# Where SyncE issues the next mask tiles: at the end of a head, or in its middle

**Profile.** One profiled execution on the slowest core, in us unless ns is written; L12 is line 12 of the kernel. 1 busy time (PEld: TensorE's weight loads), 2 busy tenths in 40 slices (PEclk: granted clock), 3 DMA queues, 4 the chain that ended last, 5 costly groups with the idle time before them and its releaser, 6 DMA issues. The chain is left out here.

```text
span 1638.8 us, 55135 instructions
## 1 busy us (share of the span) xinstructions
PE 1443.9 (88%) x22670; PEld 1351.2 (82%) x22671; DVE 1207.2 (74%) x1999; ACT 1057.6 (65%) x1296; POOL 147.8 (9%) x152
## 2 busy tenths in 40 slices
PE   7668898988988899898998458979999999999994
PEld 5568898988988899898998447968888888888883
DVE  5799998899898998998988877543444544454475
ACT  0288999999998999999999443423333433443331
POOL 0000000000000000000000043740000000000176
PEclk9979999999999999999999758998999999999997
DMA  8766454675566666564433095351111111111254
GB/s 296 260 238 242 174 217 167 236 262 206 214 219 230 245 217 243 192 232 151 154 110 110 27 287 216 122 218 49 51 40 50 51 51 38 51 51 49 67 160 148
DMA packets 118545, 259.76 MB, mean 159 GB/s; under 512 B 23441, under 2 KB 73874, under 8 KB 113362
## 3 DMA queue, kind: packets, MB, share of 16 engines
q1 hardware_dynamic: 111664, 239.94, 41.6%
q0 software_dynamic: 6144, 16.79, 3.2%
q10 hardware_dynamic: 546, 0.13, 0.0%
HBM read 191.68 MB, written 65.14 MB: 157 GB/s over the span
## 5 line engine op out<-in xcount | busy, mean ns | idle before, releaser
L331 PE MATMUL acc<-v_cur,masks 128*128 128x132 f16 x8192 | 752.0, 225 | 86.7 <-issue 29.1
L331 PEld LDWEIGHTS acc<-v_cur,masks 128*128 128x128 fp8e4 x8192 | 738.7, 100 | 96.7 <-issue 95.6
L407 ACT ACTIVATE masks<-s_cur,d_cur 128x1024 fp8e4<-128x1024 f32 x704 | 740.1, 1137 | 37.2 <-PE acc L333 37.1
L991 ACT ACTIVATE hf<-ps_h,b_sb 128x256 f32<-128x256 f32 x440 | 184.8, 471 | 385.6 <-PE ps_h L929 363.2
L333 PE MATMUL acc<-v_cur,x_sb 128*128 128x66 f16 x4096 | 377.6, 196 | 2.3 <-issue 2.3
L333 PE MATMUL acc<-v_cur,masks 128*128 128x66 f16 x4096 | 372.5, 195 | 5.0 <-issue 4.8
L333 PEld LDWEIGHTS acc<-v_cur,x_sb 128*128 128x128 fp8e4 x4096 | 367.8, 100 | 2.9 <-issue 2.9
L333 PEld LDWEIGHTS acc<-v_cur,masks 128*128 128x128 fp8e4 x4096 | 365.1, 99 | 2.8 <-issue 2.7
L946 PE MATMUL ps_y<-w_sb,hh 128*128 (+1 forms) x2640 | 304.4, 276 | 14.0 <-DVE hh L1053 14.0
L929 PE MATMUL ps_h<-xt,w_sb 128*128 128x256 f16 x2640 | 298.7, 273 | 1.1 <-ACT xt L979 1.1
L946 PEld LDWEIGHTS ps_y<-w_sb,hh 128*128 128x128 f16 x2640 | 259.6, 99 | 46.9 <-issue 7.9
(11 more groups left out here) (170 smaller groups left out, 793.6 us busy)
## 6 DMA issues: line engine op xcount, KB each, us to landing
stage<-adj_t SPq DMA_DIRECT2D x64, 1024.0 KB, 9.6
v_cur<-v_dram SPq DMA_DIRECT2D x30, 1056.0 KB, 4.9
wbuf<-w_all SPq DMA_DIRECT2D x36, 512.0 KB, 5.2
w_dram<-wbuf SPq DMA_DIRECT2D x36, 512.0 KB, 3.7
w_sb<-w_dram SPq DMA_DIRECT2D x9, 2048.0 KB, 12.5
s_cur<-s_dram SPq DMA_DIRECT2D x32, 512.0 KB, 6.3
xs<-xs_dram SPq DMA_DIRECT2D x53, 256.0 KB, 2.7
xs_dram<-zeros SPq DMA_DIRECT2D x26, 384.0 KB, 11.8
```

The lines of the kernel that those rows point to most:

```text
L331: nc.tensor.matmul(acc_tile(q, it, 0, VW), m_ring[:, slot, it * P:(it + 1) * P], v_cur[:, q, j, :], start=(j == 0 and it % 3 == 0), stop=F ...
L407: nc.scalar.activation(m_ring[:, j % (RING * GJ), :], s_cur[:, q, :], ACT.Relu, bias=d_cur[:, q, 1, j:j + 1], scale=STEP, saturate=False). ...
L991: nc.scalar.activation(hf[:, f % 4, :], ps_h[f // 2][:, (f % 2) * SLOT:(f % 2 + 1) * SLOT], ACT.Relu, bias=bias, scale=XS / (XS * WS)).the ...
```

**Timings so far.**

| what | value |
|---|---|
| median of 3 runs | 1641.33 us (1637.85 to 1647.51) |
| the profiled execution | 1640.5 us, its span 1638.8 us |
| mean granted TensorE clock | 0.947 of full speed |
| busy over the span | PE 1443.9 us (88%), DVE 1207.2 us (74%), ACT 1057.6 us (65%) |
| one ScalarE mask tile (L407) | 1137 ns, x704 |
| one conversion (L469) | about 1.22 us, x64 |
| a mask pair from issue to landing | 9.6 us median, 4.7 to 14.5 |
| HBM traffic, mean of the span | 157 GB/s |

**Computes.**

```python
h = (x @ W_w.T + W_b).reshape(Bn, H, D)
s_src = jnp.einsum('bhd,d->bh', h, a_src)
s_dst = jnp.einsum('bhd,d->bh', h, a_dst)
e = jax.nn.leaky_relu(s_src[:, None, :] + s_dst[None, :, :], negative_slope=0.2)
e = jnp.where(adj[:, :, None] == 0, jnp.float32(-1000000000.0), e)
attn = jax.nn.softmax(e, axis=1)
h_prime = jnp.einsum('ijh,jhd->ihd', attn, h).reshape(Bn, H * D)
```

**Change tried.** The two pairs for head g + 1 are issued in iteration g: the first behind the first conversion of head g (which frees staging buffer 0), the second behind the second. They stand between the weight stores of the iteration, ahead of the wait for the end of the head. The pairs for head 0 are issued ahead of the loop's other work. At g = 7 the first weight loads, and in the first block the store of the values, change places with them in the queue.

```diff
-                if b < NB - 1:
+                if g == 0:
                     for k in range(2):
-                        sp.wait_ge(S["conv_ok"], g * 2 + NPAIR - 1 + k)
-                        load_pair(b + 1, 2 * h + k, k)
-                if g == 0:
+                        sp.wait_ge(S["conv_ok"], NPAIR - 1 + k)
+                        load_pair(1, k, k)
...
+                if g == H - 1:
+                    for u in range(WB):
+                        load_unit(u)
+                u = (g - H) // 2 * WB + q
+                next_pairs = g + 1 < (NB - 1) * H
+                if next_pairs:
+                    sp.wait_ge(S["conv_ok"], NPAIR + 2 * g + 1)
+                    load_pair((g + 1) // H + 1, 2 * ((g + 1) % H), 0)
+                if b:
+                    store_unit(u)
+                if next_pairs:
+                    sp.wait_ge(S["conv_ok"], NPAIR + 2 * g + 2)
+                    load_pair((g + 1) // H + 1, 2 * ((g + 1) % H) + 1, 1)
+                if b and q:
+                    store_unit(u + 1)
                 if b == 0 and h + 2 < H:
                     sp.wait_ge(S["vb_ok"], h + 3)
                     sp.dma_start(v_dram[h + 2], v16.rearrange("p t c -> p (t c)")).then_inc(S["v_out"], 16)
-                if g == H - 1:
-                    for u in range(WB):
-                        load_unit(u)
-                if b:
-                    u = (g - H) // 2 * WB
-                    for i in ([0], [1, 2])[q]:
-                        store_unit(u + i)
```

**Effect.** New time over old: 1.0102, so slower.

The kernel became slower: 1659.69 us median (1655.51 to 1661.31) against 1641.93 us (1637.85 to 1647.51), ratio 1.0102 with a 95% interval of 1.0067 to 1.0137. That is 18 us, the other way than forecast and outside the range of 1621 to 1647 us; the profiled executions differ by 20.8 us in span (1638.8 and 1659.6).

The account below looks back on a forecast made before the run. The prediction took ScalarE as nearest to full in the attention stage, losing mostly to waits for slots TensorE frees. It took 6 us off for VectorE's mask waits and left TensorE's stops unchanged: 1641 - 6 = 1635 us, range 1621 to 1647.

Parts of the forecast that it names:

- TensorE's stops: Attention stage, 150 to 680 us: 29.1 us that no engine ended, longest 4.8, taken as the loop's turn and left unchanged.
- The gain on VectorE: Attention stage: VectorE's idle time for mask pairs, 6.3 us in five waits, goes; 6 us taken off the kernel.
- The way to be slower: Mid-head: mask pairs meet weight traffic, lengthening TensorE's stops or the value load; 12 us, 1653 us; chance of slower 0.12.
- The way to be clearly faster: Head boundary: the burst lengthens TensorE's stops; relief of a third of 29.1 us gives about 1625 us; chance of faster 0.38.

Follow-up runs that it names:

- the kernel with the turns cleared: The changed kernel with the second mask pair of odd heads issued again behind the head's end, after the loads of values and scores: 1636.5 us, ratio to before 0.9961.

**Why the prediction was wrong.**

**The main cause.** The kernel became 18 us slower because the second mask pair of each odd head, and in the first block the value store behind it, now fill the DMA engines just when TensorE's loop, which holds two heads, jumps back behind that head. TensorE's instructions come over the same engines, and they come later: at the ten such jumps of the first three blocks TensorE stood still for 58.2 us in all instead of 37.8. It starts again 1.9 to 2.3 us after the second of two instruction packets in either kernel, and that packet ended 20.3 us later in sum. Three runs show the cause. With those 11 pair loads alone put back behind the head's end the kernel took 1636.5 us (1641.0 for the kernel before, in the same series). With 1 MB of useless zeros put in their place it took 1655.7 us again. With the loop written out to turn every fourth head, and the transfers as changed, it took 1622.7 us against 1659.7.

**TensorE's stops were read rightly and then left out of the sum: this step failed.** I took the 29.1 us of stops that no engine ended for the loop's turn, which the kernel with four heads a turn confirmed, and wrote "I leave them as they are", because they are there in the block without mask loads too. That a stop exists without the mask loads doesn't say that its length is free of them. Before the change the mask pairs were issued behind the head's end, after the first of the turn's instruction packets had passed; the DMA share in the 4 us ahead of the turn at 149 us was 0.01 on the mean. After it, it was 0.90, and the term that I had put at no change grew by 20.5 us. The 29.1 us were also not all of it: the thirteen turns took 50.8 us, a part of which the waits put down to a VectorE result that had long been there. SyncE's issue times beside one turn would have told that 2 MB are put there.

**The gain on VectorE was there, about as large as forecast.** I took 6 us from VectorE's waits for mask pairs. These waits shrank from 15.7 us in 13 to 7.5 in 5 over the whole kernel, and the pairs land in 5.1 instead of 9.6 us. With the collision at the turns removed these waits were 7.2 us in 6, and the kernel was 4.4 us faster by the medians; the ratio, 0.9961 with an interval of 0.9931 to 0.9990, makes it 2 to 11 us. So the runs agree with 6 us and can't say whether it was a little too large. No run isolates these waits from the other reordering that stayed.

**The way to be slower was named, its place was not.** I had given a chance of 0.12 to longer stops of TensorE or a later value load, "half a microsecond in each of 24 heads", 1653 us, argued as contention in the middle of any head. It was about 2 us in ten odd heads. Twelve extra megabytes stored in even heads left the time at 1640.3 us; in odd heads, 1649.1.

**The way to be clearly faster was upside down.** I supposed that the burst at the head's boundary lengthened the stops, so that moving it would shorten them. At the turn at 149 us the burst started after the first instruction packet had passed; it was the quiet ahead of the turn that kept the stop short.

**A small part had its own edit.** In the first block the change also put the store of a head's values behind the second mask pair. With it put ahead of the pair the changed kernel took 1652.7 us and its first three turns 4.2 to 4.3 us instead of 6.8 to 7.2. I had read the exchange of the two in the diff and not priced it.

**What stays open.** Why an instruction packet starts so much later behind data is not shown: by the DMA records at the turn at 149 us the first began 3.5 us later relative to the stop, though a packet of this size itself took 0.9 us. The Trainium skill, "DMA: Bandwidth & Descriptors", section "Queues, rings and completion order", says that a DMA engine takes turns between its queues packet by packet; no run here shows whether the delay arises in that turn-taking or ahead of it. Nor is it shown why the delay is 3.5 to 4.5 us in the first block and about 1 to 2 us in the later ones, with the engines as full in both.

**What to carry to other kernels.**

When transfers are moved, look at what else uses the DMA engines at the new time, the instruction stream above all: find the turns of the long loops (regular stops with the releaser "issue", or with one that was reached long before, and none where the code falls through), and keep bulk traffic out of the microseconds ahead of them. Having fewer turns was worth more here than the order of transfers: four heads a turn instead of two took 37 us off the changed kernel, and left it 16.5 us faster than the kernel before; the reordering done right gave 4. The two together were not tried. A term that is "there anyway" is to be checked for what sets its length before it is left out.

**What the runs showed of the hardware.**

A turn of TensorE's long loop costs 3.1 to 4.8 us of standstill even in the kernel before, and up to 7.2 with the DMA engines full. From 85 to 945 us the kernel before, like the changed one, fetches 154 instruction packets, the one with four heads a turn 138. The Trainium skill, "Advanced Engine Details and Errata", section "ISA Cache", gives TensorE 128 KB of instruction cache in lines of 16 KB, or 256 instructions. The trace agrees on the line: 163 packets of 2.67 MB are 16.4 KB each. An estimate from that page: two heads have 2048 matmuls and weight loads, 8 such lines, and with the waits between them just more than the cache, so each pass would fetch its code anew. The trace agrees: 8 packets for each of the 16 passes and 2 more for each of the 13 turns are the 154, with 5 turns the 138. A body that fits is in this kernel too. The loops of the expert layer have bodies of 104 matmuls, each with its weight load. From 1010 to 1540 us TensorE went round some 47 times, with one packet of instructions and no gap of over 0.3 us between matmuls but one of 12.15 us, which a data transfer ended:

```profile
q8 instruction: 1, 0.02, 0.0%
```

Most stops are followed by time at the lower clock. By the trace's clock records the clock fell at ten of the 13 turns before the change and at all 13 after it, for 48 and 78 us in all; the longest such stretches, 10.2 us, belong to the two stops of 7.2 us. The windows behind the turn at 149 us, before and then after:

```profile
152.00:156.00 4.00, 3.40 (x50) 3.44 (x51) 4.00 (x8) 1.22 (x2) 0.00 (x0) 0.59 0.93 299
156.00:160.00 4.00, 4.00 (x95) 4.00 (x93) 3.05 (x5) 3.17 (x4) 0.00 (x0) 1.00 1.01 392
```

```profile
152.00:156.00 4.00, 0.08 (x2) 0.11 (x3) 4.00 (x8) 1.57 (x2) 0.00 (x0) 0.63 0.20 46
156.00:160.00 4.00, 4.00 (x52) 4.00 (x52) 0.64 (x2) 0.00 (x0) 0.00 (x0) 0.52 0.94 325
160.00:164.00 4.00, 4.00 (x96) 4.00 (x94) 2.33 (x3) 3.25 (x4) 0.00 (x0) 1.00 0.54 181
```

At the lower level, 1.2 GHz, TensorE does 52 matmuls in 4 us; at the upper 95 or 96. After the change it restarts at 1.2 GHz and stays there until about 160 us. The mean granted clock fell from 0.947 to 0.939 of full speed; in the kernel with the turns cleared it was 0.947 again, and 0.951 with a turn every fourth head. How the loss divides between the standstill and the lower clock was not separated.
